# Rest and low parts of one-hot tables computed from copies in PSUM slots, with ScalarE making the copies

**Profile.** One profiled execution on the slowest core, in us unless ns is written; L12 is line 12 of the kernel. 1 busy time (PEld: TensorE's weight loads), 2 busy tenths in 40 slices (PEclk: granted clock), 3 DMA queues, 4 the chain that ended last, 5 costly groups with the idle time before them and its releaser, 6 DMA issues.

```text
span 229.0 us, 4108 instructions
## 1 busy us (share of the span) xinstructions
PE 210.2 (92%) x1272; PEld 90.0 (39%) x1272; DVE 165.5 (72%) x171; ACT 132.2 (58%) x935; POOL 103.8 (45%) x110
## 2 busy tenths in 40 slices
PE   0489888698999999999999999999999999999995
PEld 0135432223444443433333443444335433443473
DVE  1599545475988879878798788988898789850043
ACT  2011322202499995866863679999999977931110
POOL 1778777777777777777777774000000000000000
DMA  5999999411111111111111111000000000000000
GB/s 147 233 298 392 403 393 356 104 25 27 29 28 29 23 33 26 25 29 27 29 26 29 29 24 26 1 1 0 3 1 0 1 3 0 0 3 0 0 0 0
DMA packets 8956, 16.05 MB, mean 70 GB/s; under 512 B 3066, under 2 KB 3706, under 8 KB 8936
## 3 DMA queue, kind: packets, MB, share of 16 engines
q1 hardware_dynamic: 5334, 12.32, 16.5%
q0 software_dynamic: 3328, 3.41, 7.6%
q10 hardware_dynamic: 274, 0.07, 0.1%
HBM read 15.80 MB, written 0.00 MB: 69 GB/s over the span
## 4 chain that ended last, share of the span: by engine, by line
PE 63%; POOL 25%; issue 8%; DMA 3%; DVE 0%; DVEq 0%
PE slot L493 27%; PE z_ps L524 15%; POOL kept L318 14%; POOL gathered L318 11%; PE slot L502 9%; PE slot L540 6%; PE slot L574 3%; DMA ids_sb<-ids 2%; PE f_ps L480 2%; DMA gathered<-tbl,ids_sb 1%; PE slot L509 1%; PE f_ps L551 0%; DVE slot L438 0%; DVE early L440 0%; DVEq L170 0%
## 5 line engine op out<-in xcount | busy, mean ns | idle before, releaser
L417 DVE TENSOR_TENSOR prod<-slot,e_pair 128x1024 f32<-128x1024 f32 x92 | 108.5, 1216 | 30.7 <-PE slot L493 30.7
L337 ACT ACTIVATE prod<-prod 128x64 f32<-128x64 f32 x448 | 107.2, 241 | 23.5 <-DVE prod L412 23.2
L493 PE MATMUL slot<-e_pair,k_sb 64*128 64x512 f32 x368 | 93.2, 615 | 0.0
L337 ACT ACTIVATION_READ_ACCUMULATOR prod<-prod 128x1 f32 x448 | 83.7, 187 | 0.0
L318 POOL DMA_INDIRECT gathered<-tbl,ids_sb x72 | 71.1, 988 | 26.3 <-issue 21.6
L493 PEld LDWEIGHTS slot<-e_pair,k_sb 64*128 64x128 f32 x368 | 31.6, 185 | 44.9 <-DVE prod L417 20.0
L524 PE MATMUL z_ps<-prod,select 128*32 128x512 f32 x384 | 46.2, 598 | 0.0
L318 POOL DMA_INDIRECT kept<-tbl,ids_sb x32 | 32.0, 1001 | 9.8 <-issue 9.8
L412 DVE TENSOR_TENSOR prod<-slot,kept 128x1024 f32<-128x1024 f32 x28 | 34.0, 1215 | 3.3 <-PE slot L502 3.3
L348 ACT COPY e_pair<-f_ps 128x512 f32<-128x512 f32 x16 | 9.2, 576 | 44.6 <-PE f_ps L462 23.5
L502 PE MATMUL slot<-k_sb,e_pair 64*128 64x256 f32 x224 | 29.7, 383 | 0.0
(11 more groups left out here) (30 smaller groups left out, 58.1 us busy)
## 6 DMA issues: line engine op xcount, KB each, us to landing
early<-tbl SPq DMA_DIRECT2D x6, 240.0 KB
gathered<-tbl,ids_sb POOLq DMA_INDIRECT x72, 2.4
early<-w SPq DMA_DIRECT2D x1, 1024.0 KB, 9.0
k_sb<-k_pairs SPq DMA_DIRECT2D x1, 960.0 KB, 22.1
k_sb<-k_pairs SPq DMA_DIRECT2D x1, 896.0 KB, 21.7
k_sb<-k_pairs SPq DMA_DIRECT2D x1, 832.0 KB, 20.0
early<-small_ids SPq DMA_DIRECT2D x3, 256.0 KB
k_sb<-k_pairs SPq DMA_DIRECT2D x2, 384.0 KB, 10.5
```

The costliest lines, as they stand in the source:

```text
L337: last = nc.scalar.activation(rows[:, c, j, p, :], rows[:, c, j, p, :], ACT.Copy, accum_out=z_rows[:, 2 * q + j, at:at + 1])
L417: nc.vector.tensor_tensor(to.rearrange("p (f b) -> p f b", f=2), ps[:].rearrange("p (f b) -> p f b", f=2), other, ALU.mult).then_inc(mults ...
L493: last = nc.tensor.matmul(ps[:, f * B:(f + 1) * B], k_sb[rows, n, :], e_pair[rows, l, :], start=True, stop=True)
```

**Old kernel.**

| what | value |
|---|---|
| time, median of 3 runs | 230.16 us (230.1 to 230.68) |
| the profiled execution, its own time | 230.94 us |
| its span in the trace | 229.0 us |
| TensorE matmuls busy | 210.2 us (92%) |
| VectorE busy | 165.5 us (72%) |
| ScalarE busy | 132.2 us (58%) |
| GpSimd busy | 103.8 us (45%) |
| TensorE busy from 40 to 60 us | 16.91 of 20 us |
| TensorE busy from 60 to 200 us | 139.88 of 140 us |

**Reference program.**

```python
e = jnp.stack([tbl_f[ids[:, f]] for f in range(32)], axis=1)      # (512, 32, 64)
p, q = e[:, ROW], e[:, COL]                                       # 496 pairs
kp = jnp.einsum('bpj,ipj->bpi', p, kernel)                        # kernel: (64, 496, 64)
z = jnp.sum(kp * q, axis=-1)                                      # (512, 496)
h = jnp.concatenate([z, dense_ctx], axis=1)
h = jnp.maximum(h @ W_top1 + b_top1, 0.0)                         # 512
h = jnp.maximum(h @ W_top2 + b_top2, 0.0)                         # 256
y = h @ W_top3
```

**Patch.** For each small-table stage ScalarE copies the table from SBUF into a PSUM slot that no product uses yet. VectorE subtracts the upper halves from that copy in place, ScalarE copies the result to `rest` in SBUF, and VectorE takes the low part from the PSUM slot less the rest's upper halves. VectorE makes half of a stage's one-hot matrices before the first subtraction and half between the two. ScalarE's first two tables and rests are copied in turn, the third table behind them, and the third rest behind the second stage's fields. A slot's first product waits until its low part is made.

```diff
@@ -260,6 +262,8 @@
 
             if n >= PSUM_BUFS:
                 eng.wait_ge(mults_made, mults_by[products[n - PSUM_BUFS]])
+            elif n < n_small:
+                eng.wait_ge(low_made, n + 1)
 
         def h_ps(n):
             return slots[(len(products) + n // 2) % PSUM_BUFS][:, (n % 2) * B:(n % 2 + 1) * B]
@@ -326,6 +330,22 @@
             act.dma_start(row_no[0:SMALL_P, :], row_numbers).then_inc(row_no_in, 16)
             groups_left = list(range(KC1 - 1))
 
+            def copy_rest(s):
+                act.wait_ge(rest_made, s + 1)
+                if s >= ONE_HOT_BUFS:
+                    act.wait_ge(one_hots_used, s - ONE_HOT_BUFS + 1)
+                nc.scalar.copy(rest[0:SMALL_P, s % ONE_HOT_BUFS, :], slots[s][0:SMALL_P, :]).then_inc(rest_copied, 1)
+
+            def copy_table(s):
+                act.wait_ge(small_in[s], 5 * 16)
+                nc.scalar.copy(slots[s][0:SMALL_P, :], small[0:SMALL_P, s, :]).then_inc(table_copied, 1)
+
+            for s in range(ONE_HOT_BUFS):
+                copy_table(s)
+                copy_rest(s)
+            for s in range(ONE_HOT_BUFS, n_small):
+                copy_table(s)
+
             def row_sums(i):
                 _, l, q, g = order[i]
                 act.wait_ge(mults_made, mults_by[i])
@@ -352,6 +372,8 @@
                     at, of, to = diagonal(l % 4)
                     factor = slice((1 - of) * D, (2 - of) * D)
                     nc.scalar.copy(e_diag[to * D:(to + 1) * D, at, :], e_pair[factor, l, :]).then_inc(e_diag_made, 1)
+                    if ONE_HOT_BUFS - 1 + l in range(ONE_HOT_BUFS, n_small):
+                        copy_rest(ONE_HOT_BUFS - 1 + l)
                 if i - WIDE_LAG in wide_no:
                     row_sums(i - WIDE_LAG)
                 if i == len(order):
@@ -384,13 +406,21 @@
                 if s >= ONE_HOT_BUFS:
                     dve.wait_ge(one_hots_used, s - ONE_HOT_BUFS + 1)
                 m = s % ONE_HOT_BUFS
-                for c in range(SMALL_C):
-                    nc.vector.tensor_scalar(one_hot[m][0:SMALL_P, c, :], ids_all[0:SMALL_P, s, :],
-                                            row_no[0:SMALL_P, c:c + 1], None, ALU.is_equal).then_inc(one_hots_made, 1)
-                nc.vector.tensor_tensor(rest[0:SMALL_P, m, :], small[0:SMALL_P, s, :], upper(small[0:SMALL_P, s, :]),
-                                        ALU.subtract).then_inc(rest_made, 1)
-                dve.wait_ge(rest_made, s + 1)
-                nc.vector.tensor_tensor(low[0:SMALL_P, m, :], rest[0:SMALL_P, m, :], upper(rest[0:SMALL_P, m, :]),
+
+                words = slots[s][0:SMALL_P, :]
+
+                def some(cs):
+                    for c in cs:
+                        nc.vector.tensor_scalar(one_hot[m][0:SMALL_P, c, :], ids_all[0:SMALL_P, s, :],
+                                                row_no[0:SMALL_P, c:c + 1], None,
+                                                ALU.is_equal).then_inc(one_hots_made, 1)
+
+                some(range(SMALL_C // 2))
+                dve.wait_ge(table_copied, s + 1)
+                nc.vector.tensor_tensor(words, words, upper(small[0:SMALL_P, s, :]), ALU.subtract).then_inc(rest_made, 1)
+                some(range(SMALL_C // 2, SMALL_C))
+                dve.wait_ge(rest_copied, s + 1)
+                nc.vector.tensor_tensor(low[0:SMALL_P, m, :], words, upper(rest[0:SMALL_P, m, :]),
                                         ALU.subtract).then_inc(low_made, 1)
 
             def product(i):
@@ -451,7 +481,7 @@
                 parts = (upper(small[0:SMALL_P, s, :]), upper(rest[0:SMALL_P, m, :]), low[0:SMALL_P, m, :])
                 for n, part in enumerate(parts):
                     if n == 1:
-                        pe.wait_ge(rest_made, s + 1)
+                        pe.wait_ge(rest_copied, s + 1)
                     if n == 2:
                         pe.wait_ge(low_made, s + 1)
                     for c in range(SMALL_C):
```

More of the change, by code:

```diff
@@ L232, in build @@
         one_hots_made = sem("one_hots_made")
+        table_copied = sem("table_copied")
         rest_made = sem("rest_made")
+        rest_copied = sem("rest_copied")
         low_made = sem("low_made")
```

**Forecast.** TensorE's work sets the time behind 52 us, but three stops for GpSimd's rows, 5.14 us, make it late. Less 2.97 us of added delay, 2.2 us are left: 228.0 us predicted, range 226.9 to 229.5.

**Effect.** The kernel now needs 1.4% less time.

The changed kernel took 227.17 us (median of 4 runs, 227.11 to 227.57), the kernel before on the same chip 230.13 us. The ratio is 0.9861, with a 95% interval of 0.983 to 0.9891: 3.0 us faster.

The account below looks back on a forecast made before the run.

Parts of the forecast that it names:

- GpSimd was to gain 3.35 us: GpSimd's issues beside the three subtract pairs: the loss of 1.38 + 1.38 + 0.59 us goes with one operand in PSUM.
- The rows were to be there 3.3 us earlier: At TensorE's three stops: gathered rows come about 3.3 us earlier, as GpSimd's issues are no longer held up.
- runs without stops: From the first stop on, TensorE doesn't wait, since the rows are there before it; 2.2 us are left as gain.
- ScalarE's copies were to take 1.15 us: ScalarE's added copies of 1,024 elements: estimated at 1.15 us each, twice the 0.58 of 512.
- delay the copy of the first fields by 2.4 us: ScalarE's queue: second rest and third table stand ahead, so the copy starts at about 19.0 instead of 16.57 us.
- The third rest was to cost TensorE 0.5 us more: ScalarE's copy of the third rest, between the second and third fields, costs TensorE some 0.5 us more.
- not 2.97: TensorE's delay up to the first stop, taken from the 5.14 us; it comes at about 36.3 instead of 33.4.
- All that follows moves up: Everything behind the three stops comes earlier by the 2.2 us that are left.

**Why the prediction was right, and which steps missed.**

The main cause of the measured 3.0 us: VectorE's subtractions of two SBUF operands held up GpSimd's issuing of indirect transfers, and with the first operand in PSUM they don't. With that operand alone put back into SBUF in the changed kernel, the ratio to the kernel before went from 0.986 to 1.013; single issues took up to 3.21 us instead of 1.17 at most, and the first eight ended at 22.99 us instead of 16.29. Of this swing some 2.7 us, an estimate, are TensorE's lower clock behind a stop of 4.49 us for late rows, and the rest is about the gain of the change. The Trainium skill ("SBUF — State Buffer", section "Who interferes with whom") says that a VectorE instruction with two SBUF inputs contends with a GpSimd instruction that reads SBUF. The traces agree as to VectorE's side, 1.17 us at most against 3.21, but for one subtraction with both operands in SBUF and no one-hots around it, beside which issues took 0.94 and 1.01 us; that an indirect issue reads SBUF is shown by no run here. The same section infers that a subtraction of this kind doesn't stall the making of descriptors for GpSimd's transfers; here the issues were held up, and the measurement decides.

Point by point, against 228.0 us predicted in a range of 226.9 to 229.5, and 227.17 measured. The three stops are TensorE's waits of 2.05, 2.00 and 1.09 us for gathered rows in the kernel before, 5.14 us in all. Starts are counted from VectorE's first one-hot comparison, 8.22 us in the profile before and 7.49 after. The split is the other half of the edit: half of a stage's one-hot matrices stand between its two subtractions.

- GpSimd was to gain 3.35 us, read from two issues of 2.32 us and one of 1.53 beside 0.94. It gained 3.57 over its first 16 issues. The size is right, with some luck: the three issues lost 2.91 of their length, as two of them still take 1.15 and 1.17 us and not 0.94, and the other 0.66 us came from small gains on issues that the prediction hadn't counted.
- The rows were to be there 3.3 us earlier, ahead of TensorE. Here a step was wrong. The issues for the sixth stage came 3.88 us earlier, but the rows landed only 2.4 us earlier (5.56 us behind the last issue instead of 4.1), as they now come while the matrices of the pairs still move at some 370 GB/s; rows issued in that stretch landed 5.5 us behind in the kernel before too. That the crowded DMA engines are the reason is inferred, no run parts them from the rest. The rows landed at 41.54 us, 0.04 ahead of TensorE's transposes, and TensorE was through with its work at 41.50. So rows and TensorE bind together, and that the prediction's "runs without stops" came true is luck of some hundredths of a us. With ScalarE's copy of the third table behind the first fields' copy, TensorE came 0.63 us earlier to the first stop and then stood 0.72 us for these rows; the time was the same (ratio 0.9869).
- ScalarE's copies were to take 1.15 us and measured 1.00 to 1.03. They were to delay the copy of the first fields by 2.4 us; it came 2.25 us later, counted from the first one-hot. The size is right, the reason only half, and that is luck too. ScalarE was free at 17.75 us, TensorE ended the stage at 18.05. TensorE was late by itself: the split leaves it idle for 0.74 us in the first stage, and it stayed longer at the pace of 0.43 us for a pair of 512-column matmuls before it went to 0.21. By the pace these are the levels of 1.2 and 2.4 GHz, though the granted clock is recorded as 1.00 in both. Either delay alone gives nearly the same start: with the split alone, where ScalarE has no copies to make, the first fields were copied 10.24 us behind the first one-hot. With four matmuls in TensorE's pause, after which it ended the stage at 16.34 us, ScalarE's queue set the copy, at 10.44. In the changed kernel it was 10.60.
- The third rest was to cost TensorE 0.5 us more. From the start of the second stage's one-hot matmuls to that of the fourth's it takes 8.14 us instead of 7.97, so 0.17. Before, TensorE stood 0.95 us there for the third stage's rows, a fourth stop which the prediction left out; now it stands 0.77 us there for ScalarE's copy of the second stage's fields, so 0.18 us is saved. Against that stands a new gap of 0.31 us ahead of the fourth stage.
- So TensorE came to the first of the three stops 2.34 us later than it had been ready before (25.16 us behind the first one-hot then, 27.50 now), not 2.97 (the two terms as the prediction states them, 2.4 and 0.5, give 2.9). This term, mis-sized by 0.63 us, is most of the 0.8 us between 228.0 and 227.17: 5.14 - 2.34 = 2.80 us are left, and 2.77 are seen at the third stop (44.01 us behind the first one-hot before, 41.24 after). Another 0.2 us comes at one more stop that the prediction left out. The chain of waits of the kernel before runs through GpSimd's issues up to 79.81 us and the landing of those rows at 82.28 us, and TensorE's transposes of them start at 82.32, 74.10 us behind the first one-hot. In the changed kernel, where TensorE no longer waits for rows there, they start at 78.59, 71.10 behind: 3.00 us earlier, where the stage ahead still shows 2.82.
- "All that follows moves up" held: TensorE is busy for 139.99 of the 140 us from 60 to 200, as it was before with 139.88.

The halves of the change don't pay alone. The split alone gave a ratio of 1.020: with subtractions that stand apart but read SBUF, five of the first nine issues took 1.63 to 3.21 us, and of the 3.9 us lost some 2.5, an estimate, are again the lower clock behind a stop for rows. The PSUM operands without the split gave 1.0007: GpSimd's issues stay at 1.25 us at most, but the copies of rests and tables, now in a row with VectorE's work, put the first fields' copy off from 10.60 to 13.07 us behind the first one-hot, and that is nearly all of the gain. With the granted clock at 1.000 that kernel took 229.92 to 230.24 us, at 0.985 to 0.993 it took 231.41 to 232.13, beside 231.13 (at 0.991 to 0.999) for the kernel before. The prediction hadn't spoken of the split, and counted the PSUM operands as the whole of the mechanism.

**What to carry to other kernels.**

Where GpSimd issues indirect transfers on the path and VectorE has instructions with two SBUF inputs beside them, look at the durations of single issues in the timeline: long ones mark what a PSUM operand may take away, though neither engine looks overloaded in its busy share. The copy into PSUM is paid on another engine, so its place in that engine's queue has to be costed with the gain; here it takes 2.3 of 5.1 us. And an issue gained is not a landing gained while the DMA engines are full: 3.88 us became 2.4 here. A wait that a change adds can also cost TensorE's clock, and so more than its own length: behind the wait of 4.49 us some 2.7 us more were lost, an estimate.

**What the runs showed of the hardware.**

- A VectorE subtraction of two SBUF operands that takes 1.22 us can hold up an issue by more than its own time: in the kernel with SBUF operands in the split order, issues of 2.41 and 3.21 us stand against 0.94. In the same run VectorE's subtractions keep their 1.21 to 1.23 us; GpSimd alone pays. The one subtraction of the kind with no one-hots beside it held up nothing to speak of (0.94 and 1.01 us).
- TensorE's pace doubles within the first stage, and the granted clock is recorded as 1.00 on both sides of that moment. With the same TensorE instructions and an idle time of 0.70 to 0.79 us in that stage, its last 40 matmuls took 5.84, 6.65, 6.94 and 7.26 us in four kernels that differ on other engines; without the pause they took 5.04. The Trainium skill ("TensorE: Matmul & The Clock Gate", section "What's actually happening") says that the lower clock is the default which activity releases, and that the moment differs between runs of one kernel. The traces agree with the first. The second they don't show: two profiled executions of the changed kernel took 7.26 and 7.27 us.
- The clock can be lost again after a stop in this early part, and the stop's length alone doesn't decide it. Behind 2.60 us of idleness the granted clock was 0.53 for 3 us, and behind 4.49 us 48 matmuls took 6.70 us instead of 5.37. But behind 2.81 us, with the PSUM operands and without the split, they took 5.37, at 1.00. After the 2.05 us stop of the kernel before, the same transposes took 0.66 us as elsewhere.
